# Causal attentions by rows with keys masked by head, and layer-1 queries by rows

## The diff under test

In the causal attentions queries and keys (in layer 0 the values alone) are projected onto the two sets of 64 partitions, rotated there by rows, and turned. The keys are masked by head, and one product makes eight heads' scores on 64 partitions. The exponentials are turned as they are, values are masked by side, and the sum's reciprocal multiplies the result. In layer 1 the queries are made by rows in four products, rotated and turned. Bias products come first in their sums. Eleven of the 49 value tiles are made in the layer-1 cross-attention instead of the layer-2 attention; the loads of the layer-1 feed-forward weights are issued before the experts have ended, their ternary passes are cut in halves, two of which stand in later steps; the weight folding of layer 0 is spread over more steps.

```diff
...
-                ins = V.tensor_tensor(qx[:, k, :, :], qt[:, k, :].unsqueeze(1).to_broadcast([P, HT, T]),
-                                      hm.unsqueeze(2).to_broadcast([P, HT, T]), ALU.mult)
-                ins.then_inc(S("heads_qx"), 1)
+                V.tensor_tensor(kx[:, k, :, :], ps[:, 4, k * T:(k + 1) * T].unsqueeze(1).to_broadcast([P, HT, T]), hm,
+                                ALU.mult).then_inc(S("heads_kx"), 1)
+
+        def heads_vector(L, score_scale, value_scale=1.0, behind_queries=lambda: None, behind_probs=lambda: None, behind_turns=lambda: None,
+                         done=None):
+            V.wait_ge(S("attn_vp"), ATTNS.index(L) + 1)
+            for e in range(2):
+                V.tensor_scalar(v_side.rearrange("p (j e d) -> p e j d", j=PAIRS, e=2)[:, e],
+                                ps[:, 1, 0:D].rearrange("p (j e d) -> p e j d", j=PAIRS, e=2)[:, e],
+                                c_("sidemask")[:, e:e + 1], value_scale, ALU.mult, ALU.mult).then_inc(S("heads_v"), 1)
             behind_queries()
             V.wait_ge(S("heads_scores"), HEADS.index(L) + 1)
-            vlink(V.scalar_tensor_tensor(sc_sb[:, :, :], ps[:, 2, :].rearrange("p (j s) -> p j s", j=PAIRS), score_scale,
-                                         c_("causal").unsqueeze(1).to_broadcast([P, PAIRS, T]), ALU.mult, ALU.add))
-            mx = num("head_max", PAIRS)
+            vlink(V.scalar_tensor_tensor(sc_sb[:, :, :], ps[:, 2, :].rearrange("p (h s) -> p h s", h=HT), score_scale,
+                                         c_("causal").unsqueeze(1).to_broadcast([P, HT, T]), ALU.mult, ALU.add))
+            mx = num("head_max", HT)
...
             V.wait_ge(S("softmax_exp"), SOFTMAXES.index(L) + 1)
             vlink(V.tensor_reduce(mx, pr_sb[:, :, :], X, ALU.add))
             vlink(V.reciprocal(mx, mx))
-            V.tensor_tensor(pr_sb[:, :, :], pr_sb[:, :, :], mx.unsqueeze(2).to_broadcast([P, PAIRS, T]),
-                            ALU.mult).then_inc(S("softmax_probs"), 1)
             behind_probs()
             V.wait_ge(S("heads_pturned"), 2 * (HEADS.index(L) + 1))
-            V.tensor_copy(p_t[:, 4:8, :], ps[0:T, 4, :].rearrange("p (j r) -> p j r", j=4)).then_inc(S("heads_p_t"), 1)
+            V.tensor_copy(p_t[:, 2:4, :], ps[:, 4, 0:2 * P].rearrange("p (j r) -> p j r", j=2)).then_inc(S("heads_p_t"), 1)
             behind_turns()
...
+            V.wait_ge(S("heads_y"), HEADS.index(L) + 1)
+            for k in range(KC):
+                half = slice(k * T, (k + 1) * T)
+                y = ps[half, 6, P:P + D].rearrange("p (j k e d) -> p k j e d", j=4, k=KC, e=2)[:, k]
+                ins = V.tensor_tensor(y_side[half].rearrange("p (j e d) -> p j e d", j=4, e=2), y,
...
+        def heads_turn_rows_tensor(L):
+            M.wait_ge(S("heads_rows"), ("l2a", "l3a").index(L) + 1)
+            for c in range(2):
+                half = slice(c * T, (c + 1) * T)
+                for k in range(KC):
+                    ins = M.transpose(ps[:, 3 + c, k * T:(k + 1) * T], qk_rows[half, k * P:(k + 1) * P], ident[half, half])
+                ins.then_inc(S("heads_rows_turned"), 1)
+
+        def project_sides(bank, w0, w1):
+
+            for k in range(KC):
+                for c, w in enumerate((w0, w1)):
+                    ins = M.matmul(ps[c * T:(c + 1) * T, bank, 0:D], ht[:, k, :], w(k), start=k == 0, stop=k == KC - 1)
+            return ins
+
+        def heads_tensor(L, behind_scores=lambda: None, behind_turns=lambda: None):
+            M.wait_ge(S("heads_qt"), (1, 2, 3)[HEADS.index(L)])
+            M.wait_ge(S("heads_kx"), KC * (HEADS.index(L) + 1))
+            for k in range(KC):
+                ins = M.matmul(ps[k * T:(k + 1) * T, 2, :], qt[:, k, :], kx[:, k, :, :].rearrange("p h s -> p (h s)"), start=True, stop=True)
             ins.then_inc(S("heads_scores"), 1)
             behind_scores()
-            M.wait_ge(S("softmax_probs"), SOFTMAXES.index(L) + 1)
-            for j in range(PAIRS):
-                ins = M.transpose(ps[0:T, 3 + j // 4, (j % 4) * P:(j % 4 + 1) * P], pr_sb[:, j, :], ident)
-                if j % 4 == 3:
+            M.wait_ge(S("softmax_exp"), SOFTMAXES.index(L) + 1)
+            for j in range(4):
+                ins = M.transpose(ps[:, 3 + j // 2, (j % 2) * P:(j % 2 + 1) * P], pr_sb[:, 2 * j:2 * j + 2, :].rearrange("p h s -> p (h s)"), ident)
+                if j % 2 == 1:
                     ins.then_inc(S("heads_pturned"), 1)
             behind_turns()
             M.wait_ge(S("heads_p_t"), 2 * (HEADS.index(L) + 1))
-            M.wait_ge(S("heads_v"), HEADS.index(L) + 1)
-            for h in range(H):
-                ins = M.matmul(ps[0:T, 6, P + h * DH:P + (h + 1) * DH], p_t[:, h // 2, (h % 2) * T:(h % 2 + 1) * T],
-                               v_sb[:, value_cols(h)], start=True, stop=True)
+            M.wait_ge(S("heads_v"), 2 * (HEADS.index(L) + 1))
+            v = v_side.rearrange("p (k j n) -> p j k n", k=KC, j=4)
+            for j in range(4):
+                ins = M.matmul(ps[:, 6, P + j * T:P + (j + 1) * T], p_t[:, j, :], v[:, j], start=True, stop=True)
             ins.then_inc(S("heads_y"), 1)
+
+        def turn_sides_tensor(tag):
+            M.wait_ge(S("rows"), TURNS.index(tag) + 1)
...
-            project_cols(0, 0, wa0[:, 0], D)
-            project_cols(0, 2 * T, wa0[:, 1], D).then_inc(S("attn_qk"), 1)
-            project_rows(1, wa0[:, 2], 0, D, rows[:, 0:D]).then_inc(S("attn_vp"), 1)
+            project_cols(3, 0, wa0[:, 0], D)
+            project_cols(4, 0, wa0[:, 1], D).then_inc(S("attn_qk"), 1)
+            for k in range(KC):
+                for c in range(2):
+                    ins = M.matmul(ps[c * T:(c + 1) * T, 1, 0:D], ht[:, k, :], wa0[:, 2, k, :], start=False, stop=k == KC - 1)
+            ins.then_inc(S("attn_vp"), 1)
             M.wait_ge(S("l1x_w_qk"), 16)
             l1_absorb_q(0)
-            l1_absorb_q(1)
-
-            def absorb_v(a, b):
+
+            def behind_scores():
+                l1_absorb_q(1)
                 M.wait_ge(S("l1x_w_vo"), 16)
-                l1_absorb_v(a)
-                l1_absorb_v(b)
-
-            heads_tensor("l0a", lambda h: slice(h * DH, (h + 1) * DH), lambda: absorb_v(0, 1), lambda: absorb_v(2, 3))
-            turn_tensor("l0a_o")
+                l1_absorb_v(0)
+
+            heads_tensor("l0a", behind_scores)
+            bias_tensor(0, rows[:, D:2 * D])
+            turn_sides_tensor("l0a_o")
             M.wait_ge(*cols_of("l0a_o"))
-            project_rows(0, wa0[:, 3], 0, D, rows[:, D:2 * D]).then_inc(S("projected"), 1)
+            project_rows(0, wa0[:, 3], 0, D, True).then_inc(S("projected"), 1)
+            l1_absorb_v(1)
...
+            V.wait_ge(*l1x_product("q_rope"))
+            pre = ps[:, 2, :].rearrange("p (h r) -> p h r", h=8)
+            dst = ql_rows[:, :, KV1:KV1 + R1]
+            vlink(V.tensor_tensor(ql_tmp[:, :, lo], pre[:, :, hi], sin[:, lo].unsqueeze(1).to_broadcast([P, 8, R1 // 2]), ALU.mult))
+            vlink(V.tensor_tensor(ql_tmp[:, :, hi], pre[:, :, lo], sin[:, hi].unsqueeze(1).to_broadcast([P, 8, R1 // 2]), ALU.mult))
+            vlink(V.tensor_tensor(dst, pre, cos, ALU.mult))
+            V.tensor_tensor(dst, dst, ql_tmp, ALU.add).then_inc(S("l1x_qrows"), 1)
+            V.wait_ge(*l1x_product("qturned1"))
+            V.tensor_copy(qcat_of[:, 4:8], ps[:, 4, :].rearrange("p (h c t) -> p h c t", h=4, c=2)).then_inc(S("l1x_qcat"), 1)
+            V.wait_ge(*product("l1f_sums"))
+            for m in range(3):
+                vlink(V.tensor_scalar(num(f"l1f_sc{m}"), ps[:, 7, m:m + 1], 1.0 / (FF * D), 1e-5, ALU.mult, ALU.add))
...
+            feed_forward_weights(0, 0)
...
-            for g in range(2):
-                for h in range(8 * g, 8 * g + 8):
-                    lot = slice((h % 8) * T, (h % 8 + 1) * T)
-                    M.matmul(ps[:, 1 + g, lot], w_qcat[:, h, :], qc_t[0:QC1, 0, :], start=True, stop=True)
-                    ins = M.matmul(ps[R1:P, 3 + g, lot], w_qrp[:, h, :], qc_t[0:QC1, 0, :], start=True, stop=True)
+            for bank, at in ((2, KV1), (1, 0)):
+                for c in range(2):
+                    ins = M.matmul(ps[c * T:(c + 1) * T, bank, :], qc_t[0:QC1, 0, :], w_qcat[:, 8 * c:8 * c + 8, at:at + KV1],
+                                   start=True, stop=True)
                 ins.then_inc(S("l1x_products"), 1)
-            M.wait_ge(S("l1x_qcat"), 4)
-            tern_tensor("l1f", 3, 6)
+            l3_values_tensor(3, 4)
+            M.wait_ge(S("l1x_qrows"), 2)
+            for h in range(8):
+                ins = M.transpose(ps[:, 3 + h // 4, (h % 4) * P:(h % 4 + 1) * P], ql_rows[:, h, :], ident)
+                if h % 4 == 3:
+                    ins.then_inc(S("l1x_products"), 1)
+            l3_values_tensor(4, 5)
+            M.wait_ge(S("l1x_qcat"), 2)
             M.wait_ge(S("l1_kcat_lat"), 4)
             for b in range(NB):
```

(166 more changed lines are left out.)

275 lines of the change are left out of this document (132 added, 143 removed).

## What the kernel has to compute

```python
def causal_attention(h):                 # h: normalised tokens, 64 x 256
    q, k, v = h @ Wq.T, h @ Wk.T, h @ Wv.T   # 16 heads of 16
    q, k = rope(q), rope(k)                  # layers 2 and 3
    s = q @ k.T * 16 ** -0.5 + causal        # per head, 64 x 64
    return (softmax(s) @ v) @ Wo.T

def layer_1_cross_attention(h):          # latent attention
    qc = h @ W_dq                            # 64 x 96
    q = concat(qc @ (W_uq W_uk), rope(qc @ W_qr))  # 16 heads of 64 + 64
    return softmax(q @ k_latent.T + window) @ v_latent @ (W_uv W_o)
```

## Baseline

| | before |
|---|---|
| time, median of 3 runs | 580.62 us (579.43 to 581.72) |
| profiled execution, its time | 578.03 us |
| its span | 575.9 us |
| TensorE busy, of the span | 465.0 us (81%) |
| VectorE busy | 361.1 us (63%) |
| ScalarE busy | 209.2 us (36%) |
| granted TensorE clock, mean of the span | 0.894 |
| granted TensorE clock, 151 to 172 us (layer-1 attention) | 0.50 |
| chain that ended last | PE 50%, DVE 24%, issue 17%, ACT 7% |

### Profiler output for the unedited kernel

How to read it: one execution, slowest core, us unless ns; L and a number is a source line. 1 busy time by engine, 2 the same in 40 slices (tenths; PEclk the granted TensorE clock), 3 DMA queues, 4 the chain that set the end, 5 groups by cost and what they waited for, 6 DMA issues and landing times.

```text
span 575.9 us, 8709 instructions
## 1 busy us (share of the span) xinstructions
PE 465.0 (81%) x3294; PEld 287.0 (50%) x3294; DVE 361.1 (63%) x840; ACT 209.2 (36%) x496; POOL 23.4 (4%) x33
## 2 busy tenths in 40 slices
PE   2687969999776788789886968888888888877962
PEld 1255744454464466376574434455555555545741
DVE  4623327636238545578588766798688888764445
ACT  0030116322140034342332116766666666660110
POOL 0003700000000000000000000000000000000000
PEclk9987579999755799989899879999999999999795
DMA  7999966973600011912900063000000000000000
GB/s 272 370 352 419 271 222 219 331 262 137 263 30 0 0 38 49 350 49 83 386 7 2 0 198 154 1 1 2 1 1 2 1 2 2 2 0 2 1 0 5
DMA packets 27842, 64.62 MB, mean 112 GB/s; under 512 B 3991, under 2 KB 17208, under 8 KB 25626
## 3 DMA queue, kind: packets, MB, share of 16 engines
q1 hardware_dynamic: 27162, 63.34, 31.6%
q0 software_dynamic: 640, 0.74, 0.5%
HBM read 64.00 MB, written 0.07 MB: 111 GB/s over the span
## 4 chain that ended last, share of the span: by engine, by line
PE 50%; DVE 24%; issue 17%; ACT 7%; POOL 1%; DMA 1%; DVEq 0%; POOLq 0%; SPq 0%; ACTq 0%
PE ps L1796 5%; ACT scr L1732 4%; PE ps L1420 4%; DVE scr L1653 4%; PE ps L744 4%; PE ps L1807 3%; PE ps L1786 3%; PE ps L275 3%; PE ps L282 2%; PE ps L445 2%; PE ps L413 2%; PE ps L1819 2%; PE ps L1014 2%; PE ps L762 2%; PE ps L766 2%
## 5 line engine op out<-in xcount | busy, mean ns | idle before, releaser
L1732 ACT ACTIVATE scr<-ps,scr 128x512 f32<-128x512 f32 (+1 forms) x104 | 68.4, 670 | 55.7 <-DVE scr L1654 45.8
L1653 DVE TENSOR_REDUCE scr<-ps 128x2 f32<-128x1024 f32 (+1 forms) x48 | 55.4, 1154 | 17.3 <-PE ps L1796 17.1
L1807 PE MATMUL ps<-cst,scr 128*128 128x128 f32 x392 | 53.9, 279 | 4.8 <-DVE w L1664 3.8
L1807 PEld LDWEIGHTS ps<-cst,scr 128*128 128x128 f32 x392 | 42.3, 141 | 30.0 <-issue 25.3
L1420 PE MATMUL ps<-kept,ctx_tm 128*128 128x256 f32 x196 | 49.7, 407 | 2.1 <-ACT ctx_v L1426 1.5
L1786 PE MATMUL ps<-ctx_tm,kept 128*128 128x512 f32 (+1 forms) x104 | 48.3, 588 | 0.0
L1420 PEld LDWEIGHTS ps<-kept,ctx_tm 128*128 128x128 f32 x196 | 38.2, 202 | 10.4 <-ACT ctx_v L1426 2.1
L1796 PE MATMUL ps<-w,scr 32*128 32x512 f32 (+1 forms) x208 | 29.3, 632 | 10.7 <-ACT scr L1732 9.5
L1426 ACT ACTIVATE ctx_v<-ps 128x256 f32<-128x256 f32 x49 | 18.7, 384 | 45.2 <-PE ps L1420 44.9
L413 PE MATMUL ps<-ctx_tm,ht 128*64 128x512 f32 (+1 forms) x104 | 24.3, 605 | 6.0 <-DMA ctx_tm<-in_ctx_t 5.3
L250 POOL TENSOR_TENSOR sm<-sm,half_m 64x1 f32<-64x1 f32 x13 | 7.1, 545 | 535.5 <-DVE sm L238 526.0
(11 more groups left out here) (383 smaller groups left out, 831.9 us busy)
## 6 DMA issues: line engine op xcount, KB each, us to landing
r<-in_experts_in SPq DMA_DIRECT2D x16, 768.0 KB, 5.3
ctx_tm<-in_ctx_t SPq DMA_DIRECT2D x12, 512.0 KB, 9.5
ctx_v<-in_ctx SPq DMA_DIRECT2D x12, 512.0 KB, 9.6
r<-in_experts_out SPq DMA_DIRECT2D x16, 384.0 KB, 3.6
r<-in_ctx SPq DMA_DIRECT2D x12, 512.0 KB, 8.7
ctx_v<-in_l1x_w SPq DMA_DIRECT2D x1, 2560.0 KB, 14.2
r<-in_l3a_w SPq DMA_DIRECT2D x1, 1536.0 KB, 7.2
ctx_v<-in_l1x_w SPq DMA_DIRECT2D x1, 1280.0 KB, 12.7
```

The lines of the kernel that those rows point to most:

```text
L1653: vlink(V.tensor_reduce(gmax3[:, 2 * i:2 * i + 2], scores, X, ALU.max, negate=True))
L1732: A.activation(prob3[u % 2][:, j, 0:width3(u)], ps[:, j, 0:width3(u)], ACT.Exp, bias=nrun3[:, g, h:h + 1], accum_out=sums3[:, g, h:h + 1]) ...
L1807: ins = M.transpose(ps[:, 4 + j % 2, i * P:(i + 1) * P], prob3[u % 2][:, j, i * P:(i + 1) * P], ident)
```

## Forecast, written ahead of the run

The prediction took one latency chain of small products, vector passes and copies as the bound, no engine full. Terms of -11, -7, -3 and -4.5 us from 580.62 us led to 555 us, range 547 to 565.

## Timing with the edit

New time over old: 0.943, so faster.

The kernel after takes 546.91 us (545.1 to 548.52, 3 runs) against 580.62 us: ratio 0.943, 95% interval 0.9394 to 0.9467. The profiled execution took 546.91 us with a span of 545.1 us, 30.8 us less than the span before.

The account below looks back on a forecast made before the run.

Parts of the forecast that it names:

- Layer-1 cross-attention, forecast -11: Layer-1 cross-attention: four query products replace those by head, scores start about 8 us sooner, half passes leave; sum -11 us.
- Its query term: Layer-1 query products: 18.6 us by head become eight records of about 1 us each at half clock, half overlapping the rotation.
- the transposes and copies: Layer-1 cross-attention, ahead of the scores: eight transposes and two copies are added, for which the forecast leaves 6.6 us.
- Behind the scores, forecast some -3: Layer-1 cross-attention: half a ternary pass (longer step 2.36 us) leaves ahead of the softmax, another half behind it.
- The half passes come back later, forecast up to +1.5: Layers after the layer-1 cross-attention: up to 1.5 us of the moved ternary half passes comes back there.
- Layer-0 attention, forecast -7: Layer-0 attention: folding moved, normalising pass and bias products off the chain, per-head value products halved; sum -7 us.
- the doubled value projection costs about 1 us: Layer-0 attention: projecting the values onto both sets of columns adds about 1 us.
- the two bias products: Layer-0 attention: the bias products leave the chain, 1 us.
- Layer-2 attention, forecast -3: Layer-2 attention: four value tiles become two, projections gain 1.6 us, extra value and mask passes cost 1 us; sum -3 us.
- Layer-3 attention and the bias ahead of it, forecast -4.5: Layer-3 attention: 3 us go after the exponential; with the bias of the layer ahead, -4.5 us.
- a second projection and the transposes fill the gap: Layer-3 attention: the 4.84 us projection halves, but a second projection and the transposes take up the time freed.
- The strongest way to the other side: Layer-1 value tiles and full-width products run at half clock on the chain, expert loads late: 585 us; slower given 0.04.

## Review

### Why the prediction was right or wrong

Forecast were 555 us, a range of 547 to 565, and faster with 0.93. It came to 546.91 us, just below the range: the direction was right, and so was the place of most of the gain. The gain was 34 us instead of 26. One stage went the other way, and in the largest stage a large miss ahead of the scores was partly made up by one in the other direction behind them.

**The main cause is the layer-1 cross-attention, 48.2 us before and 33.3 us after, and in it the form of the query product.** Thirty-two short products (64 records in the trace, as each leaves two), 16.4 us on the chain at half clock, became four long ones whose first two end 1.1 us after they start. With that alone put back the kernel took 558.55 us and the stage 43.5 us: 10.2 us of the 14.9. With all six half passes that make the ternary weights in this stage it is 4.0 us longer, with the value tiles taken out 3.2 us. The three add to 17.4 us, more than 14.9, since each was priced with the others in place. Where a run left the stage as it is, it took 32.0 and 32.9 us.

- *Layer-1 cross-attention, forecast -11, measured -14.9.* The mechanism was right ahead of the scores and wrong behind them. The forecast let the scores start 8 us sooner; they started 15.4 us sooner. Its query term was near by luck: 18.6 us less 4 us (eight records of 1 us at half clock, half of them hidden) is 14.6 us, and the chain gave 16.4 less 1.1, 15.3 us. The records of before overlap, so their sum is more than their time on the chain, and the new ones were far cheaper than 1 us: all eight took 1.94 us, and 3.68 us at half clock, in the run without the value tiles. The term mis-sized is the transposes and copies, for which the forecast leaves 6.6 us; they took 2.2 us on the chain. The row sums of the ternary weights, 1.3 us, also left this stretch, which was not in the sum.
- *Behind the scores, forecast some -3 (the half passes, less what comes back), measured +0.5.* This step failed. The half passes are worth about what was forecast (4.0 us measured, some 4.5 by the forecast's sum), but the new waits were put at nothing. The row sums and the pass that needs them ran under the scores before; now they come behind them, so that the softmax starts 3.7 us after the scores end, 1.2 us before. Value tiles of 3.8 us at half clock stand ahead of the transposes of the probabilities, which start 3.9 us after the exponential, 2.1 us before. What the upper clock gave to the scores (2.0 for 3.7 us) and the last products (3.7 for 6.3 us) went into that.
- *Why the new products are cheap.* Two products that write different halves of the partitions run side by side: eight products of 256 columns onto both halves took 1.95 us, four onto one half 1.94 us, both at the upper clock. In layer 1 two with 512 columns took 1.10 us, all four 1.94 us. Unpaired, at 216 ns for a record of 256 columns, the four would take 3.5 us (an estimate), so pairing is worth some 1.5 us here and the fewer, longer products the rest. The clock was 1.00 there (the upper level, 2.4 GHz) with value tiles just ahead, and 0.50 in the run without them. The Trainium skill, "TensorE: Matmul & The Clock Gate", section "Packing small matmuls — row/col tiling", says that products in different tiles of the array run at the same time, and tells columns by the start partition of the output. By that rule the trace agrees.
- *The half passes come back later, forecast up to +1.5.* Wrong. The layer-1 attention stayed at 15.3 us, the feed-forward went from 15.5 to 15.4 us; with all passes back in the cross-attention neither was shorter.
- *Layer-0 attention, forecast -7, measured -11.1 and +1.2 in the experts.* The step "the doubled value projection costs about 1 us" failed. Its eight records took 1.91 us on the chain, what the four of the value product took before (1.90 us). The scores took 1.91 us instead of 3.43 us at the same half clock, which was not in the sum, and the two bias products that left the chain had taken 1.04 and 1.05 us, where 1 us was forecast for both. With the folding alone put back the attention was 25.1 us instead of 21.5, the experts 65.3 instead of 66.3. But the same steps took 21.5 to 24.2 us and 65.4 to 66.3 us in four executions with the folding moved, as the clock fell and rose at other moments. So the folding carries between 0.8 and 2.6 us net, the form of the attention 7 us or more, and the cause of the 1.2 us in the experts stays open.
- *Layer-2 attention, forecast -3, measured +1.0.* This step had the wrong sign. Fewer value tiles ahead of it gained nothing: the input was turned 4.6 us into the stage, 4.8 us before, as VectorE's own steps take as long. The projection was indeed shorter, but VectorE, busy with dequantisation, took it up only when its own passes ended, 8.4 us into the stage, 9.1 us before. Then the keys' masking (1.30 us) came behind the long dequantising pass, and the scores (1.99 us at half clock) behind that, all on the chain; before, the masking came ahead of the pass and the scores ran under it. Taking 11 tiles away left TensorE at 0.66 of its clock instead of 0.94: with the tiles back the stage was 30.7 us instead of 31.8, the 30.8 us of before. So the lost microsecond came with the tiles' removal, and the new form by itself wins nothing there.
- *Layer-3 attention and the bias ahead of it, forecast -4.5, measured -7.6 and, in the layer ahead, -1.8.* The step that failed is "a second projection and the transposes fill the gap". From the first projection to the end of the scores it took 11.2 us before and 5.4 us after (505.46 to 510.90 us): both projections on both sets ended in 1.95 us, and two scores products in 1.08 us. Part of it is not the new form: before, three streamed products (filler on a constant, 2.76 us) stood ahead of the scores, which began 1.4 us after the masking had ended; now the scores follow 0.2 us behind it. Behind the exponential less than 2 us went, not 3: from the end of the scores to the layer sum 10.8 us became 9.0 us. Of the 1.8 us ahead about 1.2 us came ahead of that layer's second score products (350.31 - 333.81 = 16.5 us into the stage before, 326.23 - 310.96 = 15.3 us after), which leaves about 0.6 us for the rest, the bias with it. This layer took 191.3 to 191.5 us in five kernels with this code and 193.9 us in a sixth, against 193.1 us in the one profile of before, so the 1.8 us are not safely the change's.
- *The last feed-forward, +1.4, was not in the forecast,* and need not have been. The eight streamed products ahead of its first turn ran at the lower clock for most of their time, and the turn behind them started 1.4 us after its input was there instead of at once. In the five other kernels with the same steps the stage took 20.9 to 21.2 us, as before.
- *The strongest way to the other side,* half clock on the chain and late expert loads for 585 us, came only in part: the value tiles at half clock in the layer-1 stage, and the layer-2 scores. With the tiles the layer-1 stage was still 3.2 us shorter than without. The experts lost 1.2 us.

### What to carry to other kernels

Write two small products to different halves of the output partitions and the second costs nearly nothing: price a doubled product by one, not by two. On a chain of latencies, turn many short products into few long ones even at the cost of transposes and copies. Filler work that moves to another stage takes the clock with it, so look at what it leaves behind and at whether it stands ahead of a step of the chain, and ask in each stage whether the engine released by a shorter product is free to take it up. Before a difference of 1 to 3 us in one stage is given to an edit, see how much that stage differs between runs whose code is the same there.

### What the runs showed of the hardware beyond that

- TensorE's clock fell to its lower level (0.50, 1.2 GHz) and stayed there while the engine was fully busy: 12.4 of 12.4 us in the run with the queries by head, from 144.0 to 156.4 us, with products from 96 rows onto 64 streamed columns. Ahead of the fall stood idle gaps of 0.4 and 0.6 us; the kernel after has them too and kept 1.00 until 155 us, so they alone don't explain it. The Trainium skill, "TensorE: Matmul & The Clock Gate", says in the section "The HAM clock gate" that activity releases the throttle; by that rule these products should have run at 2.4 GHz, and the measurement differs:

```profile
144.00:156.40 12.40, 12.40 (x51) 9.57 (x49) 2.73 (x3) 1.02 (x1) 0.00 (x0) 0.50 0.00 1
```

- Products issued first for one set of columns and then for the other ran in pairs all the same: 1.97 us against 1.95 us.
- The clock of a stretch differs between kernels that are the same up to there: the layer-0 attention took 21.5 us at a clock of 0.74 in the kernel after and 24.2 us at 0.61 in the run with the value tiles back. Differences of a microsecond in one stage should not be explained without the granted clock beside them.
